# Attention on one core: the two halves of the softmax maxima in one transfer, issued between the loads of k and q

### What does this kernel compute?

```python
qh, kh, vh = heads(layernorm(x) @ Wq.T + bq), heads(ctx @ Wk.T + bk), heads(ctx @ Wv.T + bv)
attn = softmax(where(valid, qh @ kh.T * 16 ** -0.5, -inf))
x = x + (attn @ vh) @ Wo.T + bo
n = layernorm(x)
h = square(relu(bitlinear(n, w_gate))) * bitlinear(n, w_up)
x = x + bitlinear(h, w_down)
```

### What was edited?

The two transfers of a step's maxima become one of 16 rows, so a step adds 16 and no longer 32 to its semaphore. In the steps from 4 on, that transfer with its wait stands between the k stack's and the q stack's transfers. SyncE's loop of three rounds of four steps is written out, so its addresses and wait values are constants.

```diff
             def load_max(t):
                 sp.wait_ge(max_out_ready, t.val(1, 1))
-                for part in range(2):
-                    sp.dma_start(q_stack[R_MAX + part:R_MAX + part + 1, t.mod(4), :, :],
-                                 max_parts[part * HH:(part + 1) * HH, t.mod(2), :]).then_inc(max_loaded[t.mod(4)], 16)
+                sp.dma_start(q_stack[R_MAX:R_MAX + 2, t.mod(4), :, :],
+                             max_parts[:, t.mod(2), :]).then_inc(max_loaded[t.mod(4)], 16)
...
-            with sp.Fori(0, (STEPS_B - 4) // 4) as i:
-                for c in range(4):
-                    t = At(4 + c, i, 4)
-                    sp.wait_ge(exp_scores, t.val(UNITS, -3 * UNITS))
-                    load_k_stack(t)
-                    load_q_stack(t)
-                    load_max(t + -2)
+            for n in range(4, STEPS_B):
+                t = At(n)
+                sp.wait_ge(exp_scores, t.val(UNITS, -3 * UNITS))
+                load_k_stack(t)
+                load_max(t + -2)
+                load_q_stack(t)
...
-                    act.wait_ge(max_loaded[(s + -2).mod(4)], (s + -2).div(4, 32, 32))
+                    act.wait_ge(max_loaded[(s + -2).mod(4)], (s + -2).div(4, 16, 16))
...
-                    pe.wait_ge(max_loaded[slot], s.div(4, 32, 32))
+                    pe.wait_ge(max_loaded[slot], s.div(4, 16, 16))
```

### What does the profiler show before the change?

The page is one execution under the profiler, slowest core; times in us unless marked ns, Lnnn a source line. Parts: engine busy times, 40 slices in busy tenths (PEclk is TensorE's granted clock), DMA queues, the critical chain, the costliest instruction groups (busy, mean ns, idle before and its releaser), DMA issues.

```text
span 272.6 us, 5905 instructions
## 1 busy us (share of the span) xinstructions
PE 243.4 (89%) x1908; PEld 150.4 (55%) x1908; DVE 216.7 (79%) x424; ACT 178.4 (65%) x293; POOL 122.1 (45%) x209
## 2 busy tenths in 40 slices
PE   6899899899999999999999999989888895788944
PEld 6455456675455757466666656745455453354522
DVE  0599987979877896978878698767589999899971
ACT  3485746003889766675868758585498885788940
POOL 9311355520222155774656232236337893567430
PEclk9999999999999999999999999999999999999995
DMA  7794879889443344332334322000000110010111
GB/s 231 242 330 154 260 233 245 240 292 356 151 115 98 82 117 118 92 100 81 95 112 116 103 79 60 4 2 0 2 0 22 41 38 18 22 38 19 38 38 38
DMA packets 44824, 30.15 MB, mean 111 GB/s; under 512 B 3952, under 2 KB 44544, under 8 KB 44800
## 3 DMA queue, kind: packets, MB, share of 16 engines
q1 hardware_dynamic: 42912, 28.53, 34.4%
q10 hardware_dynamic: 1888, 1.32, 1.5%
HBM read 21.31 MB, written 8.39 MB: 109 GB/s over the span
## 4 chain that ended last, share of the span: by engine, by line
PE 42%; DVE 22%; issue 12%; POOL 9%; ACT 6%; DMA 4%; SPq 2%; ACTq 1%; DVEq 1%; POOLq 0%
PE banks L895 9%; PE banks L882 9%; PE banks L859 8%; PE banks L932 4%; PE banks L1039 4%; DVE q_stack L1329 4%; DVE rest L1143 3%; DMA bq_col<-in_L_xattn_bq 3%; POOL xn L575 3%; POOL split L450 3%; DVE split L1150 3%; DVE neg_max L1185 2%; ACT split L689 2%; PE banks L908 2%; PE banks L998 1%
## 5 line engine op out<-in xcount | busy, mean ns | idle before, releaser
L689 ACT ACTIVATE split<-banks 128x512 f32<-128x512 f32 x128 | 72.6, 594 | 40.8 <-PE banks L882 40.3
L1185 DVE TENSOR_REDUCE neg_max<-banks 128x2 f32<-128x512 f32 x128 | 84.3, 686 | 16.9 <-PE banks L859 15.9
L882 PE MATMUL banks<-q_stack,k_stack 99*128 99x256 bf16 x256 | 49.0, 275 | 2.9 <-ACT split L689 1.8
L859 PE MATMUL banks<-k_stack,q_stack 97*128 97x256 bf16 x256 | 49.1, 272 | 2.1 <-DVE neg_max L1185 1.5
L998 PE MATMUL banks<-c_tr,c_in 128*128 128x512 bf16 x128 | 33.2, 381 | 10.0 <-DVE q_stack L1329 6.3
L895 PE MATMUL banks<-split,xn 128*32 128x256 f32 x512 | 34.3, 385 | 0.7 <-ACT split L689 0.7
L882 PEld LDWEIGHTS banks<-q_stack,k_stack 99*128 99x128 bf16 x256 | 19.9, 98 | 23.2 <-ACT split L689 14.0
L575 POOL TENSOR_SCALAR xn<-k_stack 128x1024 bf16<-128x1024 f32 x16 | 16.7, 1046 | 29.5 <-ACT k_stack L752 29.5
L859 PEld LDWEIGHTS banks<-k_stack,q_stack 97*128 97x128 bf16 x256 | 24.2, 98 | 9.3 <-DVE neg_max L1185 3.5
L752 ACT ACTIVATE k_stack<-q_stack,round_col,hs 128x1024 f32<-128x1024 f32 x16 | 19.8, 1240 | 8.2 <-DVE hs L1341 8.1
L469 POOL TENSOR_SCALAR neg_parts<-neg_max 128x16 bf16<-128x16 f32 x16 | 3.3, 206 | 47.4 <-DVE neg_max L1185 47.4
(11 more groups left out here) (137 smaller groups left out, 418.8 us busy)
## 6 DMA issues: line engine op xcount, KB each, us to landing
k_parts<-split SPq DMA_DIRECT2D x8, 384.0 KB, 3.4
k_stack<-k_parts SPq DMA_DIRECT2D x16, 192.0 KB
k_stack<-k_parts SPq DMA_DIRECT2D x48, 64.0 KB
q_parts<-split SPq DMA_DIRECT2D x8, 384.0 KB, 3.8
q_stack<-q_parts SPq DMA_DIRECT2D x16, 192.0 KB
q_stack<-q_parts SPq DMA_DIRECT2D x48, 64.0 KB
out_x<-c_in SPq DMA_DIRECT2D x16, 128.0 KB, 1.7
c_in<-in_ctx SPq DMA_DIRECT2D x3, 512.0 KB, 6.6
```

The lines of the kernel that those rows point to most:

```text
L689: act.activation(probs[:, u, :], bank(2 + u % 2), ACT.Exp, scale=SCALE).then_inc(exp_done, 1)
L859: ins = pe.matmul(bank(max_bank(s, u))[:, k * S:(k + 1) * S], q_stack[0:K_MAX, slot, h, qt * P:(qt + 1) * P], k_stack[0:K_MAX, slot, h, :] ...
L882: ins = pe.matmul(bank(2 + u % 2)[:, k * S:(k + 1) * S], k_stack[0:K_EXP, slot, h, kt * P:(kt + 1) * P], q_stack[0:K_EXP, slot, h, :], sta ...
L1185: dve.tensor_reduce(neg_max[:, s.mod(2), u // 4, 2 * (u % 4):2 * (u % 4) + 2], bank(max_bank(s, u)).rearrange("p (k n) -> p k n", k=2), AX ...
```

### How fast was the old version?

| what | value |
|---|---|
| median of three runs | 276.59 us |
| profiled execution, its time and its span | 274.58 us, 272.6 us |
| TensorE, VectorE, ScalarE busy over the span | 89%, 79%, 65% |
| TensorE busy from 75 to 185 us (the attention steps) | 106.64 of 110 us, clock 1.00 |
| share of the DMA engines in that stretch | 0.30 |
| starts of SyncE's k loads, one to a step | 70.75, 78.05, 85.65, 94.83, 102.05, 110.78, 118.34, 127.52, 134.96, 144.13, 151.56, 160.29 us |

### What was predicted before the run?

The prediction took TensorE to bound the attention steps (busy 106.64 of 110 us). Six stalls of 0.4 us, 2.4 us, less some 1.0 us won, made about 1.4 us slower: 278.0 us, range 275.2 to 281.5.

### Did it help?

New time over old: 1.0263, so slower.

| | before | after |
|---|---|---|
| median, runs | 276.55 us, 4 (275.61 to 277.92) | 287.32 us, 4 (282.19 to 289.06) |
| profiled execution, its span | 274.58 us, 272.6 us | 282.19 us, 280.1 us |
| TensorE's wait for q at the first `max_unit` of a step (matmuls; weight loads) | none | 8.1 us; 10.8 us |

The ratio is 1.0263 with an interval of 1.0133 to 1.0393; it is under that of the medians because it leaves out executions more than 1.5% above the fastest of their kernel. The median lies outside the predicted range of 275.2 to 281.5 us.

What follows compares the result with a forecast made beforehand.

Steps and rivals of the forecast that it cites:

- The direction and the mechanism: Attention steps: q's transfers stand behind the wait for the maxima, so TensorE stalls in short steps; about 1.4 us slower.
- The landing: End of q's issue to its use: 1.16 us as for the small copy, plus an estimated 0.2 us for 64 KB.
- the sum: Whole kernel: six stalls of 0.4 us are 2.4 us, less some 1.0 us won, about 1.4 us slower.
- The issue: SyncE: q's transfers start near 83.5 and, at 1.84 us or somewhat less, end near 85.1 to 85.3.
- the strongest case for no loss: SyncE: constant addresses shorten q's issue to about 1.2 us, q lands just in time, 275.4 us.
- predicted stall of 0.3 to 0.5 us: Short steps, first use of q: usable at 86.5 to 86.7, against 86.16 before.
- The number of stalls: Six of twelve steps, those of about 7.5 us, stall; those of about 9 us have over a microsecond more room.
- 2.4 us: TensorE's waits for q over the kernel: six stalls of 0.4 us each.
- The gain of about 1 us: Maxima landing earlier through one transfer for two, ahead of q: 1.2 us at most, some 1.0 us in the sum.

### Why was the prediction wrong?

The main cause of the loss is the order on SyncE. The q stack's four transfers now start only when ScalarE has written the maxima of an earlier step and their copy has been issued; they land after TensorE is ready for them, and TensorE waits in program order. With the order alone put back, the kernel took 275.29 us against 276.15 us of the kernel before; with the order alone changed in the kernel before, it took 300.42 us.

Two landings, from the end of the issue to the use, on which sizes below rest: the q stack in the changed kernel (77.55 to 79.56), and the copy of the maxima in the kernel before (69.52 to 70.98).

```profile
76.13 1.42 SPq L356 DMA_DIRECT2D q_stack<-q_parts  x3
...
79.56 0.11 PEld L857 LDWEIGHTS banks<-k_stack,q_stack 97*128 97x128 bf16 x2 [1.79 <-DMA q_stack<-q_parts]
```

```profile
68.19 1.33 SPq L396 DMA_DIRECT2D q_stack<-max_parts  x2
...
70.98 0.11 PEld L882 LDWEIGHTS banks<-q_stack,k_stack 99*128 99x128 bf16 x2 [0.47 <-DMA q_stack<-max_parts]
```

- **The direction and the mechanism were right.** The prediction had the q stack fall behind the maxima and TensorE stall at the first use of q in the short steps. In the traces the matmuls' waits for q are 8.1 us, the gain from the vanished wait for the maxima 0.7 us, and the span grew by 7.5 us.
- **The landing was put too small; this is the term of the sum that failed.** The prediction took 1.16 us, the time from the end of the issue of the 4 KB copy of the maxima to its use, and added 0.2 us for a 64 KB transfer: 1.36 us. No run shows the 0.2 us. In the ten places where the changed kernel waits for q, from the end of q's issue to its use were 1.90 to 2.18 us, 0.5 to 0.8 us more; it was 1.95 us from 86.15 to 88.10, and 2.01 us from 77.55 to 79.56. The profile before gave larger figures. Of the two places where TensorE waited for the copy, the prediction took the shorter; the other, from 69.52 to 70.98, has 1.46 us. The 128 KB stores of the output took 1.7 us from issue to landing. The Trainium skill ("DMA: Bandwidth & Descriptors", section "Anatomy of one DMA — SWDGE (gpsimd) path") fits a transfer issued by GpSimd as some 2.0 us fixed plus its bytes. These transfers are SyncE's; the 1.90 to 2.18 us of q's landing lie near that fit, while the 1.16 us of the 4 KB copy do not.
- **The issue was put a little too small, and the strongest case for no loss failed on it.** After the maxima are written, the prediction had q's issue end 2.3 to 2.5 us later; it took 2.6 us (83.57 to 86.15). Constant addresses did not shorten it, while the strongest way to no loss had them shorten it to about 1.2 us: q's four issues took 1.87 us (84.28 to 86.15) against 1.84 us before. The description ahead of the prediction counts three transfers of q; there are four, 384 KB, but the 1.84 us were those of all four. Landing and issue together turn the predicted stall of 0.3 to 0.5 us into 1.21 us in a short step.
- **The number of stalls was too small.** The prediction counted six short steps and gave the long ones a microsecond of room. The trace has ten waits: seven behind short steps, 1.19 to 1.79 us each by the weight loads, and three behind long ones, 0.19 to 0.65 us. The round from one step's first score matmul to the next is 4.00 + 0.71 + 1.87 + 1.95 = 8.53 us in the short step shown, and 8.7 to 8.8 us in the three long steps that waited, nearly as long as a long step's 9, so little room was left there.
- **What the sum then gives.** By the weight loads the ten waits are 10.8 us, by the matmuls 8.1 us, where 2.4 us had been put. The gain of about 1 us is borne out: with the order put back, the single transfer and the written-out steps together made the kernel about 0.9 us faster (0.1 to 2.1 us by the interval).
- **What stands behind the wait decides.** With the wait for ScalarE put between k and q but the copy issued behind q, the kernel took 279.62 us, and TensorE waited for the copy (5.7 us by the weight loads), hardly for q. With three of q's four transfers issued ahead of the wait and only the last behind it, it took 275.26 us, not to be told from the kernel before. So it is not the waiting as such but how much issue and landing stands behind it.
- **What stays open.** The profiled executions of the changed kernel were its shortest, 282.19 and 281.72 us, and the waits account for the 7.5 us by which the first of them grew. Its medians were 287.32 and 285.43 us; the further 4 to 5 us have no cause shown. In the kernel with the order alone changed, longer landings of q and a lower TensorE clock behind the waits were seen; in the two profiles of the changed kernel neither was, and no long execution of it was profiled.

### What carries over to other kernels?

Before a wait is moved ahead of transfers in an engine's queue, write down the round that it closes, from the first use of the data through the producer of the awaited value, the issues and the landing to the next use, and compare it with the step: here 8.5 us against 7.5 us. Take the landing from transfers of like size, and put behind the wait only what must be there. In this kernel the large transfers that wait for nothing belong ahead of the small one that does, even though the small one is needed first.

### What did the runs show of the hardware?

- TensorE's clock fell behind long waits for data. In the kernel with two transfers of the maxima ahead of q, TensorE stood still for 3.0 us, and in the 6.7 us from 92.0 on the granted clock was 0.51, in effect the 1.2 GHz level; two matmuls took 0.61 us instead of 0.39, and the maxima came 6.0 us after the first score matmul instead of 4.0. Behind two waits of 1.9 us the same trace shows 1.00 once (the 2.4 GHz level, from 134 to 138 us) and 0.69 once (from 156.5 to 162 us), so a wait of that length did not always bring it. In the changed kernel, with waits of up to 1.5 us by the matmuls, the clock was 1.00 from 75 to 178 us in both profiles. The Trainium skill ("TensorE: Matmul & The Clock Gate", section "HAM oscillation — how this bites in real kernels") describes waits for DMA that leave the next tile cold; the trace agrees, with 0.51 behind the wait of 3.0 us.
- Some landings of q took much longer than the usual 2 us: 3.5 us from the end of the issue in the kernel with only the last transfer behind the maxima (99.66 to 103.14), 3.2 to 3.6 us in three of twelve in the one with the order alone changed (as from 89.32 to 92.64). In the kernel before, q's issue ended 3.57 us ahead of its use in the step looked at (82.59 to 86.16), just enough for such a delay. What makes them long was not tried.
- A 4 KB copy of the maxima, from SBUF to SBUF, was usable 1.16 and 1.46 us after the end of its issue in the kernel before, and 1.28 to 1.51 us after it in the eight places where the kernel with the wait alone waited for it. So the 1.16 us were the low end of what these traces show; what makes the difference was not tried.
